# Second layer as mask times the larger of a row factor and a column factor, with the tiles shared between three engines

### Which function is being tuned?

```python
e_src = jnp.einsum('bhnf,hf->bhn', x_proj, a_src)
e_dst = jnp.einsum('bhnf,hf->bhn', x_proj, a_dst)
e = jax.nn.leaky_relu(e_src[..., :, None] + e_dst[..., None, :], ALPHA)
beta = jax.nn.softplus(beta_tilde)
e = e + (beta * jnp.log(prior + EPS))[:, None, :, :]
e = jnp.where(adj[None, None, :, :] > 0, e, neg_inf)
attn = jax.nn.softmax(e, axis=-1)
h = jnp.einsum('bhij,bhjf->bhif', attn, x_proj)
h = h.transpose(0, 2, 1, 3).reshape(B, N, D)
return h @ W_out.T
```

### What does the change do?

The weight of an edge, divided by a factor that depends on the row alone, is the larger of a row factor g_i (from s_i) and a column factor q_j (from d_j), with another column factor folded into the values. So each tile becomes mask times max(g_i, q_j) in float32, and no step maps, splits, mask sums or branch mixing remain. Row factors of all 8 heads are computed as an 8 x 1024 tile. TensorE spreads each head's row over 128 partitions of PSUM, and VectorE makes 42 of the 64 tiles from there in one instruction each. For the other 22 tiles a DMA spreads the row in SBUF; ScalarE makes max(g, q) in two passes (Relu of g-q, then +q) and GpSimd multiplies by the mask. The values are now the stationary operand (32 columns: 16 values and the denominator), the tile is the moving one, and four column groups of TensorE are used. The context of a head comes out transposed, is copied by ScalarE and turned back by TensorE with a folding matrix.

```diff
+GPS_GROUPS = [1, 2, 1, 2, 1, 2, 2, 0]
+VEC_GROUPS = [NT // 2 - g for g in GPS_GROUPS]
...
+                sp.wait_ge(gam8_ready.sem, gam8_ready.at(b, 1))
+                for h in range(H1 - 1):
+                    if h >= 4:
+                        sp.wait_ge(over1.sem, over1.at(b, 2 * GPS_BEFORE[h - 3]))
+                    gam_in[h % 4].by(sp.dma_start(gam[:, h % 4, :], gam8[h:h + 1, :].unsqueeze(1).broadcast_to([1, P, N])), 16)
...
+                    for g in range(GPS_GROUPS[h]):
+                        n = GPS_BEFORE[h] + g
+                        for odd in range(2):
+                            t = cut1[:, 2 * (n % 2) + odd, :]
+                            gp.wait_ge(lifted1.sem, lifted1.at(b, 2 * n + odd + 1))
+                            cut1_ready.by(gp.tensor_tensor(t, t, mask_t[:, 2 * (VEC_GROUPS[h] + g) + odd, :],
+                                                           ALU.mult))
...
+                def out1(h):
+                    act.wait_ge(pv1.sem, pv1.at(b, 5 * NT // 2 * (h + 1)))
+                    if h >= 2:
+                        act.wait_ge(turned1.sem, turned1.at(b, h - 1))
+                    ctx1_out.by(act.copy(ctx1[:, h % 2, :], ps[:, 4 + h % 2, :]))
+
+                for h in range(H1):
+                    if GPS_GROUPS[h]:
+                        act.wait_ge(gam_in[h % 4].sem, gam_in[h % 4].at(b, 16 * (h // 4 + 1)))
+                    for g in range(GPS_GROUPS[h]):
+                        n = GPS_BEFORE[h] + g
+                        jt = 2 * (VEC_GROUPS[h] + g)
+                        if n >= 2:
+                            act.wait_ge(pv1.sem, pv1.at(b, 5 * GPS_AT[n - 2] + 5))
+                        for odd in range(2):
+                            over1.by(act.activation(cut1[:, 2 * (n % 2) + odd, :], gam[:, h % 4, :], ACT.Relu,
+                                                    bias=ew[:, 0, jt + odd, h:h + 1]))
+                        for odd in range(2):
+                            t = cut1[:, 2 * (n % 2) + odd, :]
+                            act.wait_ge(over1.sem, over1.at(b, 2 * n + odd + 1))
+                            lifted1.by(act.activation(t, t, ACT.Identity, bias=ew[:, 1, jt + odd, h:h + 1]))
+                    if h >= 2:
+                        out1(h - 2)
...
+                    for g in range(VEC_GROUPS[h]):
+                        n = VEC_BEFORE[h] + g
+                        if n >= 2:
+                            ve.wait_ge(pv1.sem, pv1.at(b, 5 * VEC_AT[n - 2] + 5))
+                        for odd in range(2):
+                            jt = 2 * g + odd
+                            made1_ready.by(ve.scalar_tensor_tensor(
+                                made1[:, 2 * (n % 2) + odd, :],
+                                ps[:, 2 * (h % 2):2 * (h % 2) + 2, :].rearrange("p a n -> p (a n)"),
+                                ew[:, 1, jt, h:h + 1], mask_t[:, jt, :], ALU.max, ALU.mult))
...
+                def spread1(h):
+
+                    if h >= 2:
+                        pe.wait_ge(made1_ready.sem, made1_ready.at(b, 2 * VEC_BEFORE[h - 1]))
+                    for half in range(2):
+                        ins = pe.matmul(ps[:, 2 * (h % 2) + half, :], ident[:, h:h + 1].broadcast_to([P, P]),
+                                        gamp[:, half * HALF:(half + 1) * HALF], start=True, stop=True)
+                    gam_ps.by(ins)
+
+                def values1(h, g):
...
+                    for odd in range(2):
+                        for half in range(2):
+                            c = 64 * odd + 32 * half
+                            ins = pe.matmul(ps[c:c + 32, 4 + h % 2, :], vf1[:, 2 * g + odd, h, :],
+                                            src(m, odd)[:, half * HALF:(half + 1) * HALF],
+                                            start=(g == 0), stop=(g == NT // 2 - 1))
+                    pv1.by(ins, 5)
...
+                for h in range(H1):
+                    for g in range(NT // 2):
+                        values1(h, g)
+                        if g == VEC_GROUPS[h] - 1 and h + 2 < H1:
+                            spread1(h + 2)
+                        if h >= 2 and g == 1:
+                            turn1(h - 2)
+                turn1(H1 - 2)
+                turn1(H1 - 1)
```

More of the change, by code:

```diff
@@ L44 @@
 AHEAD = [3, 3, 3, 3, 2, 2, 0, 0]
-POOL_SPLIT = 5
 SHIFT, GTOP, QTOP = 40.0, 75.0, 110.0
-ACT_TILES = 6
+FAR = QTOP + SHIFT
+GPS_GROUPS = [1, 2, 1, 2, 1, 2, 2, 0]
+VEC_GROUPS = [NT // 2 - g for g in GPS_GROUPS]
+GPS_BEFORE = [sum(GPS_GROUPS[:h]) for h in range(H1 + 1)]
+VEC_BEFORE = [sum(VEC_GROUPS[:h]) for h in range(H1 + 1)]
+VEC_AT = [h * NT // 2 + g for h in range(H1) for g in range(VEC_GROUPS[h])]
+GPS_AT = [h * NT // 2 + VEC_GROUPS[h] + g for h in range(H1) for g in range(GPS_GROUPS[h])]
 class Signal:
@@ L120, in program @@
         v2 = sb("v2", [P, NT, H1, 32])
-        v1 = sb("v1", [P, NT, H1, DH1 + 1])
+        v1 = sb("v1", [P, NT, D])
         v3 = sb("v3", [P, NT, 1, D + 1])
         gsum = sb("gsum", [P, NT, H1, DH1 + 1])
-        csum = sb("csum", [P, H1 * (DH1 + 1)])
+        csumc = sb("csumc", [P, 1])
+        meanw = sb("meanw", [1, D])
+        gamp = sb("gamp", [P, N])
+        csum3 = sb("csum3", [1, D + 1])
         stats = sb("stats", [P, NT, 6])
@@ L133, in program @@
         sd = sb("sd", [P, NT, 2 * H1])
-        dmx = sb("dmx", [P, H1])
+        dmx = sb("dmx", [P, 1])
         dmc = sb("dmc", [P, 1])
@@ L137, in program @@
         dmax = sb("dmax", [P, H1])
-        arg = sb("arg", [P, 4, NT, H1])
-        ew = sb("ew", [P, 4, NT, H1])
+        arg = sb("arg", [P, 2, NT, H1])
+        ew = sb("ew", [P, 2, NT, H1])
         tm = sb("tm", [P, 2, NT, H1])
@@ L146, in program @@
         bias3 = sb("bias3", [P, 2])
+        cols = sb("cols", [P, 3])
+        fold = sb("fold", [P, 64])
+        bias1 = sb("bias1", [P, 1])
         ones_k = sb("ones_k", [P, 2], BF16)
@@ L156, in program @@
         stk = arena[:, 1, :].bitcast(BF16).rearrange("p (h n) -> p h n", n=N)
-        step = maps[:, 0:4, :].rearrange("p t n -> p (t n)").bitcast(BF16).rearrange("p (t n) -> p t n", n=N)
-        sbc = maps[:, 4:6, :]
         resid = maps[:, 0:2, :]
@@ L161, in program @@
         ctx2 = maps[:, 4:8, :].rearrange("p t (s n) -> p (t s) n", n=HALF)
-        sign = parts[:, :, :, :].rearrange("p a b n -> p (a b) n")[:, 0:4, :]
         F1 = DH1 + 1
         F3 = D + 1
-        kview = arena[:, 1, :].bitcast(BF16)
-        r1 = kview[:, 0:NT * H1 * 6 * F1].rearrange("p (t h s r f) -> p t h s r f", h=H1, s=2, r=3, f=F1)
+        vf1 = arena[:, 1, 0:NT * H1 * 32].rearrange("p (t h f) -> p t h f", h=H1, f=32)
+        gam8 = gamp[0:H1, :]
+        gam = arena[:, 0, :].rearrange("p (s n) -> p s n", n=N)
+        ctx1 = arena[:, 1, NT * H1 * 32:NT * H1 * 32 + N].rearrange("p (s n) -> p s n", n=HALF)
+        made1 = maps[:, 0:4, :]
+        cut1 = maps[:, 4:8, :]
         vf3 = gsum[:, :, :, :].rearrange("p t h f -> p (t h f)")[:, 0:NT * F3].rearrange(
@@ L215, in program @@
         lin_out = signal("lin_out", 2)
-        top1 = signal("top1", 2)
-        top1T = signal("top1T", 2)
+        top1 = signal("top1", 1)
+        top1T = signal("top1T", 1)
         top_diag = signal("top_diag", 2)
@@ L220, in program @@
         args_ready = signal("args_ready", 2)
[L221 to L226, removed]
+        weights = signal("weights", 3)
+        rows_ps = signal("rows_ps", 3)
+        bias1_ready = signal("bias1_ready", 1)
+        capped1 = signal("capped1", 1)
+        gam8_ready = signal("gam8_ready", 1)
+        gam_ps = signal("gam_ps", H1)
+        gam_in = [signal(f"gam_in{s}", 32 - 16 * (s == 3)) for s in range(4)]
+        csumc_ready = signal("csumc_ready", 1)
+        meanw_ps = signal("meanw_ps", 1)
+        minus_q = signal("minus_q", 1)
+        vf1_ready = signal("vf1_ready", 1)
+        made1_ready = signal("made1_ready", 2 * VEC_BEFORE[H1])
+        over1 = signal("over1", 2 * GPS_BEFORE[H1])
+        lifted1 = signal("lifted1", 2 * GPS_BEFORE[H1])
+        cut1_ready = signal("cut1_ready", 2 * GPS_BEFORE[H1])
+        pv1 = signal("pv1", 5 * NT * H1 // 2)
+        ctx1_out = signal("ctx1_out", H1)
+        turned1 = signal("turned1", H1)
+        step3_ready = signal("step3_ready", NT)
         capped3 = signal("capped3", 1)
@@ L246, in program @@
         p2_ready = signal("p2_ready", H1 * NT)
-        pv2 = signal("pv2", H1 * NT // 2)
+        pv2 = signal("pv2", 3 * H1 * NT // 2)
         ctx2_out = signal("ctx2_out", H1)
@@ L405, in inv_root @@
                         ln_rstd.by(gp.tensor_tensor(rstd[:, tiles], mv[:, tiles, 1], neg_half[:, tiles], ALU.pow))
[L407 to L419, removed]
                 def add_row(dst, src, v):
@@ L530, in high_parts @@
                                            ps[:, 2 * u:2 * u + 2, :]))
[L532 to L549, removed]
                 def sums_out(c):
@@ L566, in batch @@
                 turn_out(hT, 2, 1)
```

(209 more changed lines are left out.)

147 lines of the change are left out of this document (22 added, 125 removed).

### Where does the old version spend its time?

One profiled execution on the slowest core, in us unless ns is written; L12 is line 12 of the kernel. 1 busy time (PEld: TensorE's weight loads), 2 busy tenths in 40 slices (PEclk: granted clock), 3 DMA queues, 4 the chain that ended last, 5 costly groups with the idle time before them and its releaser, 6 DMA issues.

```text
span 3802.9 us, 53767 instructions
## 1 busy us (share of the span) xinstructions
PE 2761.0 (73%) x16837; PEld 1267.0 (33%) x16837; DVE 2525.2 (66%) x7028; ACT 1649.7 (43%) x1861; POOL 764.5 (20%) x626
## 2 busy tenths in 40 slices
PE   2766967679676787678776687866978569685696
PEld 1142342423424234242242423333333333323334
DVE  4776566855668556676567765777657766667664
ACT  1463524635245353364433544335544445344352
POOL 0331013300133001430023301233012320123200
PEclk8887978879788898888988888887988779898698
DMA  3001010010100101001010010100101000010000
GB/s 91 18 4 31 5 45 6 1 34 1 45 6 1 34 1 45 6 1 34 1 45 6 4 32 1 45 6 10 26 1 46 6 16 20 1 45 1 21 14 6
DMA packets 64725, 72.57 MB, mean 19 GB/s; under 512 B 18672, under 2 KB 37744, under 8 KB 64432
## 3 DMA queue, kind: packets, MB, share of 16 engines
q1 hardware_dynamic: 64432, 68.95, 7.6%
HBM read 10.03 MB, written 4.19 MB: 4 GB/s over the span
## 4 chain that ended last, share of the span: by engine, by line
issue 55%; DVE 14%; PE 13%; POOL 9%; ACT 4%; SPq 4%; DMA 0%; DVEq 0%; POOLq 0%; ACTq 0%
SPq L335 4%; DVE maps L926 3%; PE ps L1242 2%; PE ps L1212 2%; PE ps L1256 2%; ACT maps L561 2%; PE ps L1193 2%; PE ps L1202 1%; POOL rstd L405 1%; DVE maps L1101 1%; PE ps L1309 1%; DVE maps L896 1%; POOL arena L460 1%; POOL arena L457 1%; POOL arena L461 1%
## 5 line engine op out<-in xcount | busy, mean ns | idle before, releaser
L1023 DVE CUSTOM_DVE_ANT_0 junk<-ps,block_n 128x512 bf16<-128x512 f32 x1024 | 664.9, 685 | 373.4 <-issue 368.3
L594 ACT ACTIVATE maps<-ps 128x1024 f32<-128x1024 f32 x512 | 522.8, 1024 | 428.6 <-PE ps L1381 426.6
L1360 PE MATMUL ps<-arena 96*128 96x512 bf16 x1024 | 426.3, 420 | 107.6 <-DMA arena<-ones_b 80.7
L548 ACT ACTIVATE parts<-maps,sd 128x1024 bf16<-128x1024 f32 x384 | 412.2, 1138 | 210.4 <-DVE maps L896 204.5
L926 DVE SCALAR_TENSOR_TENSOR maps<-ps,limit_t 128x1024 f32<-128x1024 f32 x256 | 307.7, 1202 | 190.0 <-PE ps L1242 189.8
L405 POOL TENSOR_TENSOR rstd<-mv,neg_half 128x4 f32<-128x4 f32 x96 | 95.7, 1011 | 1627.8 <-DVE mv L772 1627.8
L1379 PE MATMUL ps<-arena 97*128 97x512 bf16 x1024 | 400.2, 391 | 19.1 <-ACT arena L584 18.2
L561 ACT ACTIVATE maps<-maps 128x1024 f32<-128x1024 f32 x256 | 270.6, 1057 | 306.4 <-DVE maps L926 306.4
L1381 PE MATMUL ps<-block_t,neg_ident_b 128*128 128x512 bf16 x1024 | 398.6, 389 | 0.0
L1242 PE MATMUL ps<-arena 128*128 128x512 bf16 (+1 forms) x1024 | 302.7, 425 | 84.4 <-DMA arena<-parts 84.3
L1324 PE MATMUL ps<-arena,maps 128*128 128x102 bf16 x4096 | 253.9, 216 | 112.2 <-DVE maps L899 62.1
(11 more groups left out here) (227 smaller groups left out, 4120.7 us busy)
## 6 DMA issues: line engine op xcount, KB each, us to landing
arena<-parts SPq DMA_DIRECT2D x192, 128.0 KB, 2.4
arena<-parts SPq DMA_DIRECT2D x768, 32.0 KB, 2.0
maps<-in_adj SPq DMA_DIRECT2D x1, 4096.0 KB, 12.8
xin<-in_x SPq DMA_DIRECT2D x8, 512.0 KB, 4.0
arena<-parts SPq DMA_DIRECT2D x64, 64.0 KB, 2.0
out_x<-xr SPq DMA_DIRECT2D x8, 512.0 KB, 3.3
wqkv<-in_L_gnn_w_qkv SPq DMA_DIRECT2D x1, 192.0 KB, 5.0
ffn<-in_L_gnn_w SPq DMA_DIRECT2D x2, 64.0 KB, 3.6
```

What stands on the lines that cost most here:

```text
L548: sign_ready.by(act.activation(sign[:, k % 4, :], src, ACT.Sign, bias=sd[:, jt, nh + h:nh + h + 1]))
L594: p2_ready.by(act.activation(maps[:, n % 4, :].rearrange("p (a n) -> p a n", a=2), ps[:, 2 * (n % 2):2 * (n % 2) + 2, :], ACT.Exp))
L1023: nat_used.by(ve.tensor_tensor_reduce(junk[:, n % 3, :], ps[:, 6 + n % 2, :], block_n[:, it, half * HALF:(half + 1) * HALF], 1.0, -3.0e38, ...
L1360: nat_ps.by(pe.matmul(ps[:, 6 + n % 2, :], stq[0:K2, h, it * P:(it + 1) * P], stk[0:K2, h, half * HALF:(half + 1) * HALF], start=True, sto ...
```

### How fast was the old version?

| | us |
|---|---|
| time, median of 3 runs | 3807.7 (3807.42 to 3808.62) |
| profiled execution, its own time | 3804.66 |
| span of the profiled execution | 3802.9 |
| TensorE busy | 2761.0 (73%) |
| VectorE busy | 2525.2 (66%) |
| ScalarE busy | 1649.7 (43%) |
| GpSimd busy | 764.5 (20%) |

### What did the forecast say?

VectorE was taken to bound the old kernel; four balanced loads would follow. First tile near 1140, some 66 us for heads, 4 us finishing: output near 1210, saving 21.5 us a graph, 172 over eight: 3635 us, range 3565 to 3715.

### Did it help?

New time over old: 1.1327, so slower.

The changed kernel takes 4313.5 us (median of 4 runs, 4311.9 to 4317.9) against 3808.2 us before: 1.1327 times as long, 95% interval 1.1308 to 1.1347. That is 505 us more, 63 us a graph.

The account below looks back on a forecast made before the run.

Parts of the forecast that it names:

- the slow copy: Row copies reading one partition 128 times: at 15 us apiece, seven hold the layer until about 1250; about 3950 us; slower 0.09.
- 16 us for a pair of heads: In the layer's tile stretch: estimated time per pair of heads, as engines with two group buffers won't overlap fully.
- 70 (66 and 4): After the first tile: some 66 us for all heads, then 4 us to turn and scale the last heads.
- the forecast's chain of a ScalarE and GpSimd group: In the layer's tile making: one group takes about 4.2 + 4.7 us plus hand-overs.
- TensorE's value matmuls: In the layer: 32 groups of four column-tiled matmuls at about 1 us, 32 us a graph.
- The first tile: At the layer's front: comes after projection, maximum, two activations and one spread, near 1140, some 12 us earlier.
- VectorE's tile: VectorE's load in the layer: 42 tiles at 1.20 us, 50 us.
- ScalarE's pass: ScalarE's load in the layer: 44 passes at 1.06 us, 47 us.
- GpSimd's product: GpSimd's load in the layer: 22 products at 2.36 us, 52 us.
- the forecast's sum: Whole layer: from projection at 1124.26 us to output near 1210 instead of 1232, saving 21.5 us a graph.

### Why was the prediction wrong?

The main cause of the slowdown is the seven copies a graph that spread a head's row factors over the partitions. Each reads 512 KB out of one partition at 27.9 GB/s and takes 18.8 us; the last lands 134 us after the first is issued, in a layer that lasted 108 us before. With nothing changed but the source, so that a copy reads all 128 partitions once, a copy lands in 3.0 us and the kernel takes 3869.6 us instead of 4313.5. What binds the copy is a path that neighbouring partitions share: reading partitions 0 to 3 it took 20.8 us, reading 0, 4, 8 and 12 it took 4.93 us.

- **The forecast of 3635 us left the row copies out of its sum.** That is the step that failed. It took the rows as present when ScalarE wants them, since no transfer of this kind stood in the trace before; the slow copy was put aside as the unlikely way to a slower kernel, at 15 us a copy and 3950 us, with a chance of 0.09 for any slower end. The mechanism named there is the one that came, at 18.8 us a copy. That case was mis-sized as well: it ended the layer 126 us after its start, and 168.3 us were measured, as the seventh row landed 142.9 us after the start and 25.5 us of work still followed it.
- **A second step failed behind it: 16 us for a pair of heads, from engine loads and two group buffers.** With the rows fetched through device memory the kernel still took 3875.0 us, 1.9% over the kernel before. From the first tile to the last scaled output it needed 97.3 us a graph where the forecast had 70 (66 and 4). ScalarE's copy of the context of head h-2 stands behind its own tiles of head h in program order. TensorE can't begin head h before that copy, and those tiles wait for buffers that TensorE frees with head h-1. Moving the copy ahead of the tiles, with the rows through memory, gave 3702.3 us, 173 us less; the same stretch fell to 75.9 us. The order was in the diff, and the forecast's chain of a ScalarE and GpSimd group didn't follow it to TensorE's next head.
- **One delay hides the other.** With the slow row copies in place, moving the copy of the context ahead gains 17 us (4313.5 to 4296.8); with fast rows it gains 173. The profile of the changed kernel names this wait (419.8 us in which TensorE's value matmuls waited for the copy of the context), but what it costs can't be read there, since the copy stood behind tiles that waited for slow rows.
- **The other terms were nearer.** The first tile was forecast some 16 us after the layer's start and came after 15.6. VectorE's tile was put at 1.20 us and took 1.275, ScalarE's pass at 1.06 and took 1.13, GpSimd's product at 2.36 and took 2.13. TensorE's value matmuls were put at 32 us a graph and took 45.4 (363.2 / 8), and 36.2 (289.8 / 8) in the kernel with both delays out of the way. That kernel is 2.7% faster than before, 3702.3 us against a forecast of 3635. In its third graph the layer took 91.4 us where the forecast's sum had 86: over eight graphs that is 43 of the 67 us. The rest lies outside the layer and its cause stays open. In that run GpSimd's tiles release most of TensorE's remaining idle time ahead of the value matmuls (91.0 of 143.5 us); what a different share of tiles would bring wasn't tried.

The fetch through device memory was slower than expected (3875.0 for 3600 to 3750 us) for the same reason as the forecast: the order of ScalarE's work was not in it.

### What carries over to other kernels?

Price every new transfer by where it reads as well as by its bytes: a broadcast out of one partition is a different transfer from a copy of the same size out of 128. Where an engine in program order both feeds a later consumer and releases a buffer for an earlier one, put the release ahead of the feeding, and follow each wait round the loop of engines before summing their loads. After a large loss is removed, look at the trace again: the loss may have covered a second one that eats the gain.

### What did the runs show of the hardware?

- 512 KB within SBUF took 18.8 us out of one partition, 20.8 us out of partitions 0 to 3, 4.93 us out of partitions 0, 4, 8 and 12, and landed 3.0 us after issue out of all 128. The destination was all 128 partitions each time. The Trainium skill, SBUF — State Buffer, section on the DMA port swizzle, groups partitions by ports in this way.
- The busy share of the DMA engines doesn't tell whether copies are slow: for the same 98.31 MB the hardware queue's packets took 29.8% of the engines' time when rows came from one partition, 12.9% when they came from partitions 0 to 3, where copies were slower still, and 9.4% when they came from all. The GB/s beside it do (28, 25 and, with partitions four apart, 106 in a stretch of copies).
- GpSimd multiplied a 128 x 1024 float32 tile by the bf16 mask in 2.13 us, where its float32 products of that size before took 2.36 us.
- Where TensorE waited more, its granted clock was lower. From the first tile to the last scaled output of the third graph, the clock was on average 0.72 of full speed in the changed kernel, 0.81 with rows through device memory and 0.92 with the copy of the context moved ahead too, means between its two levels (1.2 and 2.4 GHz). The same 360 matmul instructions kept it busy for 69.0, 66.0 and 57.9 us, so some of what each repair gained is clock.
